# Moving the fp16 high parts of fourteen experts' weights from ScalarE to GpSimd in a fused recurrence and mixture-of-experts kernel

## The chip, the cores and the metric

The kernel runs as one program on all 8 cores of one Trainium2 chip. Each core handles a quarter of the time steps of one of two sequences (256 tokens), and nothing passes between cores. The metric is the device time in microseconds of the slowest core. The engines of a core are TensorE (PE in the profile; PEld is its weight load), VectorE (DVE), ScalarE (ACT), GpSimd (POOL) and SyncE (SP, which here only issues DMAs).

## The reference

Two layers are computed; the second half of the first layer is what the change touches.

```python
# layer 0: gated recurrence over 1024 steps, then a mixture of 14 experts
h   = L0_cond_ref(cond, x, ...)                    # z, r, tanh recurrence; 256 features
logits = h @ gate_w.T;  probs = softmax(logits)
top2_p, top2_i = top_k(probs, 2);  w = top2_p / sum(top2_p)
hh  = gelu(einsum('nd,edf->nef', h, w1) + b1)      # every expert, 256 -> 512
all_out = einsum('nef,efd->ned', hh, w2) + b2      # 512 -> 256
x   = x + clip(h + w[:, 0:1]*out0 + w[:, 1:2]*out1, -100, 100)
# layer 1: modulated 256x256 product, then a ternary-weight gated FFN (256 -> 1024 -> 256)
x   = x + L1_ffn_ref(L1_cond_ref(x, cond, weight), w_gate, w_up, w_down)
```

## The kernel before

Up to about 129 us the kernel solves the recurrence by a fixed-point iteration with scans. From there to about 231 us runs the **expert stage**: all 14 experts for the core's 256 tokens, summed with gate weights that are zero for experts not chosen. Then comes layer 1.

**Two parts of a number.** TensorE multiplies in fp16, and the result must be better than fp16. So each fp32 operand is split into a high part (the value rounded to fp16) and a low part (value minus high part, again fp16). Each product is three products: high x high, low x high and high x low. A weight matrix of an expert is 128x1024 in fp32; each expert has two, w1 (`which` = 0) and w2 (`which` = 1), loaded by one DMA into `main` or `head` (8 slots in turn). The split goes into `w_split_sb`, which holds two experts: expert e uses half e % 2.

**The work of one expert in the stage:**
- high part of w1 and of w2: ScalarE, `high(e, which)`, L710, a copy with scale 64 from fp32 to fp16. It may start when the half of `w_split_sb` is free, that is when expert e-2 has used it: for w1 after `up(e-2)`, for w2 after `down(e-2)`.
- low parts: VectorE, `low(e, which)`, L1070: fp32 weight times 64 minus high part.
- first layer: TensorE, `up(e, half)`, L469, 24 matmuls of 256 columns in two halves.
- gelu: ScalarE, `hidden(e)`, L720, and the high part of its result, L723.
- low part of the hidden values: VectorE, `hidden_low(e)`, L1066.
- second layer: TensorE, `down(e)`, L482, 24 matmuls.
- sum: VectorE, `accumulate(e)`, L1140, twice 128x256, gate times PSUM result plus sum so far.

TensorE's order is down(e), up(e+2), down(e+1), up(e+3) and so on. VectorE's program has for each e from 1 on: `hidden_low(e+1)`, `low(e+1, 1)`, `low(e+3, 0)`, `accumulate(e)`, and then some layer-1 preparation: a reduction over 128x2048 at e = 5, 6, 7 (L1107), and two steps each of making ternary weights, over 128x2048 in fp32, at e = 8 to 12 (L1125, L1127, L1129). ScalarE's has `hidden(e)`, `high(e, 1)`, `high(e+2, 0)`.

**Order and waits.** Every engine runs its own list in the order written, and semaphores join them. `LATER` is the order in which the high parts of experts 2 to 13 are made; `hi_made` counts them, and a low part waits for the count of its own high part (`done_at`). `lo_made` counts the low parts; `up` and `down` of TensorE wait for it, and so do SP's loads into reused slots (experts 10 to 13). Experts 0 and 1 are split earlier, inside the recurrence.

**GpSimd** makes constants at the start, then waits for the end of the recurrence (`loop_done`), multiplies the layer-1 mixing weights (L281, L282), waits for ScalarE's sums of squares (L736) and makes the norm (L284, L287).

Of the kernel before, what the change touches and what calls it, by code (L numbers as in the profile page):

```python
# [6 lines left out]
NB, T, D = 2, 1024, 256  # L7
KD = D // P
NE, FF = 14, 512
# [6 lines left out]
NT = TOK // P  # L16
# [18 lines left out]
W_SCALE = 2.0 ** 6  # L35
# [14 lines left out]
ALU, ACT = mybir.AluOpType, mybir.ActivationFunctionType  # L50
# [7 lines left out]
def build(nc, a):  # L58
    ctx = ExitStack()
    with ctx:  # L60
        def sb(name, shape, dt=F32):
# [23 lines left out]
        w_raw = lambda e, i: cut(raw(e), i * half_words, half_words)  # L85
        w_part = lambda e, i, part: cut(w_split_sb[:, e % 2], (2 * i + part) * half_words, half_words)
# [67 lines left out]
        mix_y, mix_sq = (mix_pair[:, i].rearrange("p (k c) -> p k c", k=KD) for i in range(2))  # L154
# [8 lines left out]
        msum, dnorm, x_max, x_step, x_inv, x_scale, g_step, u_step, h_max, h_step, h_inv, d_step = (  # L163
            cut(room, 8344 + NT * i, NT) for i in range(12))
# [45 lines left out]
        ld_e = [ctx.enter_context(nc.semaphore(f"ld_e{e}")) for e in range(NE)]  # L210
# [8 lines left out]
        LATER = [(2, 0), (3, 0)] + [p for e in range(2, NE) for p in ((e, 1), (e + 2, 0)) if p[0] < NE]  # L219
# [38 lines left out]
        @block.gpsimd  # L258
        def _(pool):
            g = nc.gpsimd  # L260
            g.memset(ident[:], 0.0).then_inc(s["pool_chain"], 1)
            g.memset(ident_bf[:], 0.0).then_inc(s["pool_chain"], 1)
            g.iota(desc_i[:], pattern=[[-1, NE]], base=NE, channel_multiplier=0).then_inc(s["pool_chain"], 1)
            pool.wait_ge(s["pool_chain"], 3)
            for m in (ident, ident_bf):
                g.affine_select(out=m[:], in_=m[:], compare_op=ALU.not_equal, fill=1.0,
                                base=0, pattern=[[-1, P]], channel_multiplier=1).then_inc(s["const_made"], 1)
            g.tensor_copy(desc[:], desc_i[:]).then_inc(s["const_made"], 1)
            g.memset(ones[:], 1.0).then_inc(s["const_made"], 1)
            pool.wait_ge(s["const_made"], 2)  # L270
            g.tensor_scalar(ident_in[:], ident[:], INJECT, None, ALU.mult).then_inc(s["const_made"], 1)
            g.tensor_scalar(ident_half[:], ident[:], INJECT / 2, None, ALU.mult).then_inc(s["const_made"], 1)
            g.memset(mhalf[:], -0.5).then_inc(s["pool_chain"], 1)
            g.memset(round_up[:], ROUND).then_inc(s["pool_chain"], 1)
            g.tensor_scalar(ident_h[:], ident[:], 1.0 / H_SCALE, None, ALU.mult).then_inc(s["const_made"], 1)

            pool.wait_ge(s["ld_small"], 16 * 7)
            pool.wait_ge(s["ld_c"], 16 * 3)
            pool.wait_ge(s["loop_done"], 1)
            for k in range(KD):  # L280
                g.tensor_scalar(mix_y[:, k], mixw[:, k], cond_col[:, k:k + 1], D ** -0.5, ALU.mult, ALU.mult).then_inc(s["mix_chain"], 1)  # L281
            g.tensor_tensor(mix_sq, mix_rows[:], cond_bc[:].unsqueeze(1).broadcast_to([P, NT, D]), ALU.mult).then_inc(s["msq_made"], 1)  # L282
            pool.wait_ge(s["msum_made"], NT)
            g.tensor_scalar(msum[:], msum[:], 1e-8, None, ALU.add).then_inc(s["mix_chain"], 1)  # L284
            pool.wait_ge(s["mix_chain"], KD + 1)
            pool.wait_ge(s["pool_chain"], 5)
            g.tensor_tensor(dnorm[:], msum[:], mhalf[:], ALU.pow).then_inc(s["dnorm_made"], 1)  # L287
# [274 lines left out]
        def _(act):  # L562
            A = nc.scalar.activation
# [137 lines left out]
                act.sem_inc(s["zt_s"], -(END - FIRST))  # L701
                next_limit(act, "limit_act", 1, bodies)

            def high(e, which):
                act.wait_ge(ld_e[e], 16)
                if which:
                    act.wait_ge(s["dn_made"], NT * (e - 1))
                else:
                    act.wait_ge(s["up_made"], 2 * (e - 1))
                A(w_part(e, which, 0), w_raw(e, which), ACT.Copy, scale=W_SCALE).then_inc(s["hi_made"], 1)  # L710

            def hidden(e):
                for half in range(2):
                    act.wait_ge(s["up_made"], 2 * e + half + 1)
                    if e:
                        act.wait_ge(s["hid_made"], e)
                    if e > 1:
                        act.wait_ge(s["dn_made"], NT * (e - 1))
                    for f in (2 * half, 2 * half + 1):
                        A(hid[:, f], p_up[e % 2][half][:, f % 2 * TOK:(f % 2 + 1) * TOK], ACT.Gelu, bias=b1_sb[:, e, f:f + 1],  # L720
                          scale=1.0 / PRE_SCALE).then_inc(s["gelu_made"], 1)
                    act.wait_ge(s["gelu_made"], KF * e + 2 * half + 2)
                    A(hid_hi[:, e % 2, 2 * half:2 * half + 2], hid[:, 2 * half:2 * half + 2], ACT.Copy).then_inc(s["hid32_made"], 1)  # L723
# [4 lines left out]
            act.wait_ge(s["ex_asked"], 1)  # L728
            A(ex[:], dl[:], ACT.Exp).then_inc(s["ex_made"], 1)
            hidden(0)  # L730
            high(*LATER[0])
            hidden(1)
            high(*LATER[1])
            act.wait_ge(s["msq_made"], 1)
            for t in range(NT):
                A(mix_sq[:, t], mix_sq[:, t], ACT.Square, scale=D ** -0.5, accum_out=msum[:, t:t + 1]).then_inc(s["msum_made"], 1)  # L736
            for e in range(2, NE):
                hidden(e)
                if e == 2:
                    act.wait_ge(s["gateT_made"], 1)  # L740
                    A(gateT, p_small[0:NE, P:P + TOK], ACT.Copy).then_inc(s["gateT_copied"], 1)
                high(e, 1)
                if e + 2 < NE:
                    high(e + 2, 0)

            act.wait_ge(s["x_chain"], NT + 4)
            act.wait_ge(s["pool_chain"], 5)
# [12 lines left out]
            for n in range(2 * NT - 1):  # L760
                t, half = n // 2, n % 2
# [527 lines left out]
```

## Time and profile before

| | |
|---|---|
| median of 3 runs | 252.79 us (252.78 to 254.8) |
| the profiled execution | 255.76 us, with a span of 253.5 us on its slowest core (core 2) |
| spans of the 8 cores | 248.8 to 253.5 us |
| busy on core 2: TensorE, VectorE, ScalarE, GpSimd | 199.8, 196.0, 164.3, 6.8 us |
| expert stage on core 2 | from about 132 to 229 us |

A span goes from the first to the last instruction of a core. Durations of single instructions are from the profiled execution; engines pipeline a little, so an instruction may begin before the one ahead of it has ended. "Idle before" gives the time an engine stood before an instruction and what ended it. The granted clock of TensorE is given in parts of full speed.

### The profile page before, as it was taken

The numbers are of one execution on the slowest core, as the hardware profiler recorded it, in microseconds if no ns is written. First come the engines' busy times: TensorE is split into PE (matmuls) and PEld (weight loads), VectorE is DVE, ScalarE is ACT, GpSimd is POOL, SyncE is SP. The second block draws the span as 40 slices with busy tenths as digits, with TensorE's granted clock in tenths as the row PEclk, the third lists the DMA queues.
The fourth block names the chain that finished last, engine by engine and source line by source line (L and its number), as shares of the span: only waits on it lengthen the run. The fifth ranks groups of instructions, "written<-read, shape, count | busy, mean of one in ns | idle before, by whom it ended". The sixth has DMA issues, their size and how long they took to land.

```text
span 253.5 us, 4567 instructions; the slowest of 8 cores (248.8 to 253.5 us)
## 1 busy us (share of the span) xinstructions
PE 199.8 (79%) x1397; PEld 149.2 (59%) x1398; DVE 196.0 (77%) x356; ACT 164.3 (65%) x307; POOL 6.8 (3%) x21
## 2 busy tenths in 40 slices
PE   0385799994999967755349799999999999964834
PEld 0283466663888834423137676888888888742322
DVE  0067789999798999999946737666999999996392
ACT  3236878882988887764658875677777777610640
POOL 5000000000000000000003020000000000000000
PEclk9999999999999999999957988888888888888675
DMA  5999920000492000000008995445100000000001
GB/s 159 260 322 353 332 98 0 3 1 0 133 261 109 0 1 0 3 0 0 1 4 229 282 310 175 143 129 171 61 0 0 3 0 4 1 0 0 0 0 41
DMA packets 4946, 22.75 MB, mean 90 GB/s; under 512 B 1198, under 2 KB 1596, under 8 KB 2748
## 3 DMA queue, kind: packets, MB, share of 16 engines
q1 hardware_dynamic: 4492, 22.47, 28.4%
q8 instruction: 11, 0.18, 0.3%
q14 instruction: 11, 0.09, 0.1%
q10 hardware_dynamic: 432, 0.01, 0.1%
HBM read 22.21 MB, written 0.26 MB: 89 GB/s over the span
## 4 chain that ended last, share of the span: by engine, by line
PE 55%; DVE 17%; issue 12%; ACT 10%; DMA 4%; DVEq 1%; ACTq 1%; PEldq 0%
PE bank L300 17%; PE bank L482 16%; PE bank L469 14%; DMA real<-in_real 4%; PE bank L295 3%; ACT room L627 2%; DVE room L920 2%; ACT room L720 1%; PE bank L383 1%; DVE room L995 1%; DVE room L926 1%; DVE room L1066 1%; DVE state L840 1%; DVE room L1204 1%; PE bank L414 1%
## 5 line engine op out<-in xcount | busy, mean ns | idle before, releaser
L482 PE MATMUL bank<-w_split_sb,room 128*128 128x256 f16 x336 | 46.0, 303 | 4.2 <-DVE w_split_sb L1070 2.3
L482 PEld LDWEIGHTS bank<-w_split_sb,room 128*128 128x128 f16 x336 | 35.9, 108 | 12.4 <-issue 5.3
L300 PE MATMUL bank<-parts 128*128 128x256 f16 x192 | 29.0, 307 | 14.4 <-ACT parts L577 7.0
L469 PE MATMUL bank<-hT_hi,w_split_sb 128*128 128x256 f16 x224 | 39.4, 307 | 0.0
L627 ACT ACTIVATE room<-bank,vb_act 128x256 f32<-128x256 f32 x72 | 30.2, 475 | 13.3 <-PE bank L300 13.0
L720 ACT ACTIVATE room<-bank,b_sb 128x256 f32<-128x256 f32 x56 | 23.4, 467 | 17.6 <-PE bank L469 14.8
L300 PEld LDWEIGHTS bank<-parts 128*128 128x128 f16 x192 | 20.5, 109 | 19.6 <-issue 15.6
L300 PE MATMUL bank<-room,parts 128*128 128x256 f16 x144 | 21.5, 272 | 8.0 <-DVE room L1000 8.0
L469 PEld LDWEIGHTS bank<-hT_hi,w_split_sb 128*128 128x128 f16 x224 | 24.5, 110 | 5.0
L295 PE MATMUL bank<-pre,ident_in 128*128 128x512 f16 x72 | 23.8, 385 | 4.4 <-DVE room L926 4.4
L1066 DVE TENSOR_TENSOR room<-room 128x1024 f16<-128x1024 f32 x14 | 17.1, 1221 | 11.0 <-ACT room L723 11.0
L469 PE MATMUL bank<-hT_lo,w_split_sb 128*128 128x256 f16 x112 | 24.5, 305 | 0.0
L300 PEld LDWEIGHTS bank<-room,parts 128*128 128x128 f16 x144 | 13.4, 97 | 17.8 <-issue 11.7
L300 PE MATMUL bank<-state,parts 128*128 128x256 f16 x160 | 23.5, 278 | 0.0
L1070 DVE SCALAR_TENSOR_TENSOR w_split_sb<-main,w_split_sb 128x1024 f16<-128x1024 f32 x16 | 19.2, 1219 | 1.5 <-ACT w_split_sb L710 1.5
L840 DVE TENSOR_TENSOR_SCAN state<-keep,taken 128x515 f16<-128x515 f16 x16 | 19.6, 1228 | 0.1
L723 ACT ACTIVATE room<-room 128x512 f16<-128x512 f32 x28 | 17.6, 630 | 2.6
L300 PEld LDWEIGHTS bank<-state,parts 128*128 128x128 f16 x160 | 16.0, 100 | 5.1 <-issue 0.6
L710 ACT ACTIVATE w_split_sb<-main 128x1024 f16<-128x1024 f32 x16 | 16.3, 1040 | 0.0
L920 DVE TENSOR_TENSOR_SCAN room<-room 128x515 f32<-128x515 f32 x12 | 14.7, 1227 | 0.7
L469 PEld LDWEIGHTS bank<-hT_lo,w_split_sb 128*128 128x128 f16 x112 | 12.3, 110 | 2.6
L1140 DVE SCALAR_TENSOR_TENSOR room<-bank,room 128x256 f32<-128x256 f32 x28 | 12.2, 477 | 0.7 <-PE bank L482 0.5
(181 smaller groups left out, 285.5 us busy)
## 6 DMA issues: line engine op xcount, KB each, us to landing
main<-in_w SPq DMA_DIRECT2D x10, 1024.0 KB, 10.9
head<-in_w SPq DMA_DIRECT2D x4, 1024.0 KB, 8.3
head<-in_pairs SPq DMA_DIRECT2D x5, 512.0 KB, 9.3
pre<-in_wgT SPq DMA_DIRECT2D x1, 1024.0 KB, 13.1
pre<-in_wuT SPq DMA_DIRECT2D x1, 1024.0 KB, 15.7
pre<-in_wdT SPq DMA_DIRECT2D x1, 1024.0 KB, 19.2
head<-in_uw SPq DMA_DIRECT2D x1, 768.0 KB, 13.4
x_res<-in_x_res SPq DMA_DIRECT2D x1, 256.0 KB
```

The costliest lines, as they stand in the source:

```text
L295: mm(sums(gt, n)[:], weights[:], pre[:, part, gt, n % NBL], start=(part == pieces[0]), stop=True, skip_group_check=True)
L300: last = mm(sum_m(gt, n, m), weights[:, gt, k, m * P:(m + 1) * P], values[:, k], start=(first and k + m == 0), stop=True, skip_group_check ...
L469: last = mm(p_up[e % 2][half][:, f % 2 * TOK:(f % 2 + 1) * TOK], w1_part(e, part)[:, k, f * P:(f + 1) * P], states[:, k], start=(i + k == ...
L482: last = mm(p_dn(e, t), values[:, e % 2, f, t * P:(t + 1) * P], w2_part(e, part)[:, f], start=(i + f == 0), stop=(i == 2 and f == KF - 1), ...
L627: last = A(values[:, n % of, m], sum_m(gt, n, m), ACT.Tanh, bias=vb_act[:, gt * KD + m:gt * KD + m + 1], scale=0.5 / SUM_SCALE)
L710: A(w_part(e, which, 0), w_raw(e, which), ACT.Copy, scale=W_SCALE).then_inc(s["hi_made"], 1)
L720: A(hid[:, f], p_up[e % 2][half][:, f % 2 * TOK:(f % 2 + 1) * TOK], ACT.Gelu, bias=b1_sb[:, e, f:f + 1], scale=1.0 / PRE_SCALE).then_inc(s ...
L723: A(hid_hi[:, e % 2, 2 * half:2 * half + 2], hid[:, 2 * half:2 * half + 2], ACT.Copy).then_inc(s["hid32_made"], 1)
L840: V.tensor_tensor_scan(flat(state16[:, n % NBL])[:, 0:SPAN], flat(keep16[:, n % 3])[:, 0:SPAN], flat(taken16[:, n % 2])[:, 0:SPAN], 0.0, A ...
L920: V.tensor_tensor_scan(flat(state32[:, n % NBL])[:, 0:SPAN], flat(keep[:, n % 3])[:, 0:SPAN], flat(taken[:, n % 2])[:, 0:SPAN], 0.0, ALU.m ...
L1066: V.tensor_tensor(hid_lo[:, e % 2], hid, hid_hi[:, e % 2], ALU.subtract).then_inc(s["hid_made"], 1)
L1070: V.scalar_tensor_tensor(out=w_part(e, which, 1), in0=w_raw(e, which), scalar=W_SCALE, in1=w_part(e, which, 0), op0=ALU.mult, op1=ALU.subt ...
```

## The change

The 24 high parts of experts 2 to 13 are made by GpSimd with a `tensor_scalar` (times 64, fp16 out) instead of by ScalarE with an activation; waits, order and the count `hi_made` are kept. Four of them stand ahead of the mixing products, the other 20 behind them and ahead of the norm. ScalarE's squares (L736) move from behind expert 1 to ahead of expert 5.

```diff
+            def high(e, which):
+                pool.wait_ge(ld_e[e], 16)
+                if which:
+                    pool.wait_ge(s["dn_made"], NT * (e - 1))
+                else:
+                    pool.wait_ge(s["up_made"], 2 * (e - 1))
+                g.tensor_scalar(w_part(e, which, 0), w_raw(e, which), W_SCALE, None, ALU.mult).then_inc(s["hi_made"], 1)
+
             pool.wait_ge(s["loop_done"], 1)
+            for p in LATER[:4]:
+                high(*p)
             for k in range(KD):
                 g.tensor_scalar(mix_y[:, k], mixw[:, k], cond_col[:, k:k + 1], D ** -0.5, ALU.mult, ALU.mult).then_inc(s["mix_chain"], 1)
             g.tensor_tensor(mix_sq, mix_rows[:], cond_bc[:].unsqueeze(1).broadcast_to([P, NT, D]), ALU.mult).then_inc(s["msq_made"], 1)
+            for p in LATER[4:]:
+                high(*p)
             pool.wait_ge(s["msum_made"], NT)
...
-                A(w_part(e, which, 0), w_raw(e, which), ACT.Copy, scale=W_SCALE).then_inc(s["hi_made"], 1)
...
             hidden(0)
-            high(*LATER[0])
             hidden(1)
-            high(*LATER[1])
-            act.wait_ge(s["msq_made"], 1)
-            for t in range(NT):
-                A(mix_sq[:, t], mix_sq[:, t], ACT.Square, scale=D ** -0.5, accum_out=msum[:, t:t + 1]).then_inc(s["msum_made"], 1)
             for e in range(2, NE):
+                if e == 5:
+                    act.wait_ge(s["msq_made"], 1)
+                    for t in range(NT):
+                        A(mix_sq[:, t], mix_sq[:, t], ACT.Square, scale=D ** -0.5, accum_out=msum[:, t:t + 1]).then_inc(s["msum_made"], 1)
                 hidden(e)
...
-                high(e, 1)
-                if e + 2 < NE:
-                    high(e + 2, 0)
```

GpSimd's list from the end of the recurrence on was, before (`room` holds the mixing weights and norms):

```order
L281 TENSOR_SCALAR room<-mixw,cond_col 128x256 [waits ld_small,ld_c,loop_done]
L281 TENSOR_SCALAR room<-mixw,cond_col 128x256
L282 TENSOR_TENSOR room<-mix_rows,cond_bc 128x512
L284 TENSOR_SCALAR room<-room 128x2 [waits msum_made]
L287 TENSOR_TENSOR room<-room,mhalf 128x2 [waits mix_chain,pool_chain]
```

The same place in the changed kernel, the first nine rows (lines are the changed kernel's; `ld_e` is a weight load):

```order
L283 TENSOR_SCALAR w_split_sb<-main 128x1024 [waits ld_small,ld_c,loop_done,ld_e2,up_made]
L283 TENSOR_SCALAR w_split_sb<-main 128x1024 [waits ld_e3,up_made]
L283 TENSOR_SCALAR w_split_sb<-main 128x1024 [waits ld_e2,dn_made]
L283 TENSOR_SCALAR w_split_sb<-main 128x1024 [waits ld_e4,up_made]
L291 TENSOR_SCALAR room<-mixw,cond_col 128x256 x2
L292 TENSOR_TENSOR room<-mix_rows,cond_bc 128x512
L283 TENSOR_SCALAR w_split_sb<-main 128x1024 [waits ld_e3,dn_made]
L283 TENSOR_SCALAR w_split_sb<-head 128x1024 [waits ld_e5,up_made]
L283 TENSOR_SCALAR w_split_sb<-main 128x1024 [waits ld_e4,dn_made]
```

24 copies now stand in a list that had five instructions; w1 copies wait for `up_made`, w2 copies for `dn_made`, in turn, and the two norm instructions come after all of them.

ScalarE's list around experts 2 and 3 was, before:

```order
L741 ACTIVATE room<-bank 14x256 [waits gateT_made]
L710 ACTIVATE w_split_sb<-main 128x1024 [waits ld_e2,dn_made]
L710 ACTIVATE w_split_sb<-main 128x1024 [waits ld_e4,up_made]
L720 ACTIVATE room<-bank,b_sb 128x256 [waits up_made,hid_made,dn_made]
L720 ACTIVATE room<-bank,b_sb 128x256
L723 ACTIVATE room<-room 128x512 [waits gelu_made]
L720 ACTIVATE room<-bank,b_sb 128x256 [waits up_made,hid_made,dn_made]
```

and is now, at the same place (L744 is the L741 of before, L724 the L720, L727 the L723):

```order
L744 ACTIVATE room<-bank 14x256 [waits gateT_made]
L724 ACTIVATE room<-bank,b_sb 128x256 [waits up_made,hid_made,dn_made]
L724 ACTIVATE room<-bank,b_sb 128x256
L727 ACTIVATE room<-room 128x512 [waits gelu_made]
L724 ACTIVATE room<-bank,b_sb 128x256 [waits up_made,hid_made,dn_made]
```

The two copies between experts are gone from ScalarE. The lists of TensorE, VectorE and SyncE are as before.

## Rows read from the trace of the kernel before

**Rows 1.** The cores: span, and mean granted TensorE clock.

```profile
core 2: 253.5 us, clock 0.885
core 7: 252.0 us, clock 0.951
```

**Rows 2.** Stretches of core 2: start:end, length, busy by engine, granted clock, DMA.

```profile
157.00:182.00 25.00, 25.00 (x193) 20.71 (x191) 17.48 (x22) 18.55 (x31) 0.00 (x0) 0.81 0.43 136
182.00:217.00 35.00, 35.00 (x269) 29.06 (x268) 34.58 (x36) 26.62 (x45) 0.00 (x0) 0.81 0.01 1
```

**Rows 3.** Stretches of core 7; PE, PEld, DVE, ACT, POOL, then granted clock.

```profile
182.00:217.00 35.00, 29.20 (x261) 24.85 (x258) 34.58 (x38) 23.65 (x42) 0.00 (x0) 1.00 0.01 1
217.00:231.00 14.00, 9.20 (x56) 6.78 (x56) 10.89 (x18) 3.33 (x7) 0.00 (x0) 0.88 0.00 0
```

**Rows 4.** Timeline of VectorE on core 2: start us, us, instruction, [idle before].

```profile
158.01 1.23 DVE L1066 TENSOR_TENSOR room<-room 128x1024 f16<-128x1024 f32 x1 [0.88 <-ACT room L723]
...
196.66 1.22 DVE L1066 TENSOR_TENSOR room<-room 128x1024 f16<-128x1024 f32 x1
197.79 2.35 DVE L1070 SCALAR_TENSOR_TENSOR w_split_sb<-main,w_split_sb 128x1024 f16<-128x1024 f32 x2
...
217.10 1.22 DVE L1066 TENSOR_TENSOR room<-room 128x1024 f16<-128x1024 f32 x1
...
222.68 1.22 DVE L1066 TENSOR_TENSOR room<-room 128x1024 f16<-128x1024 f32 x1
```

**Rows 5.** Groups of the page: xcount, busy us, mean ns, idle before and releaser.

```profile
L482 PE MATMUL bank<-w_split_sb,room 128*128 128x256 f16 x336 | 46.0, 303 | 4.2 <-DVE w_split_sb L1070 2.3
...
L710 ACT ACTIVATE w_split_sb<-main 128x1024 f16<-128x1024 f32 x16 | 16.3, 1040 | 0.0
```

**Rows 6.** Waits of VectorE, 139 to 231 us: us in total, times, longest.

```profile
DVE room L1066 <- ACT room L723: 11.0, 7, 2.6
DVE w_split_sb L1070 <- ACT w_split_sb L710: 1.5, 1, 1.5
```

**Rows 7.** Groups of GpSimd's instructions.

```profile
L281 POOL TENSOR_SCALAR room<-mixw,cond_col 128x256 f32<-128x256 f32 x2 | 1.0, 482 | 128.6 <-DVEq L1050 128.5
...
L272 POOL TENSOR_SCALAR ident_half<-ident 128x128 f16<-128x128 f32 x1 | 0.5, 527 | 0.1
...
L273 POOL MEMSET mhalf<- 128x2 f32 x1 | 0.1, 99 | 0.1
```

**Rows 8.** Timeline of core 2, 133 to 136.2 us, VectorE and GpSimd.

```profile
133.03 0.19 DVE L1074 TENSOR_SCALAR room<-bank 128x28 f32<-128x28 f32 x1 [2.21 <-DVEq L215]
...
134.18 1.26 POOL L282 TENSOR_TENSOR room<-mix_rows,cond_bc 128x512 f32<-128x512 f32 x1
...
134.81 0.67 DVE L1080 TENSOR_TENSOR room<-room 128x28 f32<-128x28 f32 x1
...
135.87 0.19 DVE L1082 TENSOR_TENSOR room<-room 128x28 f32<-128x28 f32 x1
```

**Rows 9.** Single lines on core 0: duration ns min/median/max, first and last start.

```profile
L281 POOL TENSOR_SCALAR room<-mixw,cond_col x2: 485/510/536, 133.3 to 133.9; 128x256 f32<-128x256 f32 x2
...
L1076 DVE TENSOR_TENSOR room<-room x1: 189/189/189, 133.9 to 133.9; 128x28 f32<-128x28 f32 x1
```

**Rows 10.** Groups of VectorE's instructions, 139 to 231 us.

```profile
L1140 DVE SCALAR_TENSOR_TENSOR room<-bank,room 128x256 f32<-128x256 f32 x28 | 12.2, 477 | 0.7 <-PE bank L482 0.5 <-DVE room L1156 0.2
...
L1107 DVE TENSOR_REDUCE room<-pre 128x1 f32<-128x2048 f32 x3 | 6.8, 2276 | 0.0
...
L1127 DVE TENSOR_SCALAR pre<-pre 128x2048 f32<-128x2048 f32 x3 | 3.7, 1224 | 0.2
```

**Rows 11.** Timeline of VectorE on core 7.

```profile
135.63 0.19 DVE L1074 TENSOR_SCALAR room<-bank 128x28 f32<-128x28 f32 x1 [2.20 <-DVEq L215]
```

**Rows 12.** Timeline of TensorE on core 7.

```profile
217.90 2.78 PE L482 MATMUL bank<-w_split_sb,room 128*128 128x256 f16 x24 [1.26 <-DVE w_split_sb L1070]
223.48 4.45 PE L482 MATMUL bank<-w_split_sb,room 128*128 128x256 f16 x24 [2.81 <-DVE w_split_sb L1070]
```

More of the change, by code:

```diff
@@ L702, in _ @@
                 next_limit(act, "limit_act", 1, bodies)
[L704 to L709, printed above, removed]
-                A(w_part(e, which, 0), w_raw(e, which), ACT.Copy, scale=W_SCALE).then_inc(s["hi_made"], 1)
             def hidden(e):
```

## The prediction

> **What bounds the kernel now.** Only the expert stage changes. The list of cores shows core 2 as the slowest at 253.5 us, with the lower mean clock; core 7 ends at 252.0 [rows 1]. The table of stretches says why. On core 2 TensorE is granted 0.81 of full speed and is busy in every microsecond from 157 to 217 [rows 2]. On core 7 it is granted 1.00 and is idle for 5.8 of the 35 us from 182 to 217 [rows 3]. VectorE is busy for 34.58 of these 35 us on both. So from about 182 us VectorE has no room: on core 2 TensorE just covers it, on core 7 it sets the pace itself. ScalarE, whose work is taken away, is busy for 26.62 of the 35.
>
> I call **body e** the piece of VectorE's program that begins with the low part of expert e+1's hidden values (L1066): that, two weight splits (L1070), two accumulations (L1140), then in bodies 5 to 7 a reduction (L1107), in 8 to 12 two ternary steps (L1125 to L1129). The starts of L1066 on core 2 give the pace [rows 4]: bodies 2 to 7 take (196.66 - 158.01)/6 = 6.44 us, bodies 8 to 10 (217.10 - 196.66)/3 = 6.81, body 11 takes 5.58.
>
> **What the change takes away.** 24 copies of 1.04 us leave ScalarE (16 of them in [rows 5]), 25 us in all, some 2 us per body. That is worth nothing on core 2 where TensorE is never idle. VectorE's waits for ScalarE are 11.0 us for gelu results, which come at TensorE's pace, and one of 1.5 us for a copy [rows 6]; TensorE stands for 4.2 us in all ahead of L482, 2.3 of it for a weight split [rows 5], and that one is late because VectorE has no gap ahead of it: the last L1066 starts without a wait [rows 4]. I put the gain at 0; all of the 4.2 us is its upper bound. The squares on ScalarE move to expert 5, into time that the copies left. The moved work issues no DMA; SP's loads of experts 10 to 13 wait for a split of VectorE and drift with it, some experts ahead of their use. The two small weight-norm instructions queue behind all copies on GpSimd, but VectorE asks for them only after the last accumulation, so they are hidden unless GpSimd itself is late.
>
> **What it adds: a copy on GpSimd.** No row has it at 128x1024. The nearest [rows 7]: a tensor_scalar over 256 columns took 0.48 us, a two-column memset 0.10; (0.48 - 0.10)/256 is 1.49 ns per column, so 0.10 + 1024 x 1.49 ns = 1.63 us, and four times the row is 1.93. The copy's own form (one constant, fp16 out) took 0.53 over only 128 columns; times eight that would be 4.2, but 0.53 at 128 beside 0.48 at 256 columns looks like a fixed part. Below, I take ScalarE's 1.04, as no row shows GpSimd faster. I choose 1.7, near the first two. Two copies then fill 3.4 us of a body, so GpSimd alone does not become the bound.
>
> **What it adds: a shared way into the buffer.** The trace shows GpSimd and VectorE holding each other up. In the routing chain VectorE's small two-input instructions take 0.19 us, as L1082; but L1080, begun while GpSimd ran L282, took 0.67 and ended at 135.48, 0.04 after L282's end at 135.44 [rows 8]. The other way round, on core 0 the second of GpSimd's two L281 took 536 ns where the first took 485; VectorE's two-input L1076 ran undisturbed at 189 ns at that moment [rows 9]. So whoever starts second waits. The Trainium skill has the same rule ("SBUF — State Buffer", section "Who interferes with whom"): a VectorE instruction with two SBUF inputs, or in a two-port mode, and a GpSimd instruction that reads SBUF exclude each other for a whole instruction. The row of L1080 agrees.
>
> L1066 and both L1070 have two inputs in SBUF: three at a pitch of 1.13 to 1.14 us (197.79 - 196.66 in [rows 4]) are 3.42 per body. The ternary steps pass 2048 fp32 columns in 1.22 us [rows 10], twice the rate of L1066's 1024, so I count them as users of the second way too: 2.4 per body. The accumulations (2 x 0.48, one operand from PSUM) and the reduction (2.28) [rows 10] I take to be free of it.
>
> A body then takes at least VectorE's time on the shared way plus the larger of 3.4 us of copies and the rest of VectorE's work. The ends of TensorE's groups ask for the copies up to an expert ahead, so one is nearly always waiting when VectorE lets go, and the accumulations run beside it: I take this well-packed sum. The badly packed one lets nothing overlap.
>
> Start: the first two copies meet the routing chain and the first L1066; each can hold VectorE for up to 1.7 us, and L1080's 0.48 is no longer lost: +1.5 (0 to 2.9). Body 1: the mixing products (2 x 0.48 + 1.26 us) now come between copies, beside TensorE's base product: +0.5 (0 to 2.2). Bodies 2 to 7: 3.42 + 3.4 = 6.82 against 6.44, +0.38 x 6 = +2.3; badly packed, 7.78 in the three without and 10.06 in the three with a reduction, +14.9. Bodies 8 to 10: 3.42 + 2.4 + 3.4 = 9.22 against 6.81, +7.2; badly packed 10.18, +10.1. Body 11, with L1066, one split and one copy: 2.28 + 2.4 + 1.7 = 6.38 against 5.58, +0.8 (to 1.8). Body 12 has no copy left: 0.
>
> That is +12.3 us on core 2's schedule, 31.9 badly packed. Core 7 starts the stage 135.63 - 133.03 = 2.60 us later than core 2 [rows 8, 11] and made that up by its clock. Where the shared way sets the pace it can't; it becomes the slowest and adds 2.6, together +14.9. From the profiled execution's 255.76 us (span 253.5 and 2.3 around it) that is 270.7; that execution lies 2.97 above the median of 252.79, so on the median 267.7, say **268 us**.
>
> The skill's price of a copy stands apart: "GPSIMD Engine Reference", section "Elementwise — side-by-side cycle accounting", has 1.8 cycles per element at best, an estimate of 1.54 us for 1024 columns at the 1.2 GHz of "Trainium Kernel Development and Optimization", section "NeuronCore Architecture". The whole would be some 3 us lower by it; no row here has this width.
>
> **The rivals.** *Short copies* of 1.04 us: bodies 2 to 7 fit, 8 to 10 take 3.42 + 2.4 + 2.1 = 7.9 (+3.3), the start 0.7: +4, 257 us. For it: ScalarE's pace; against: 1.49 ns per column.
>
> *Badly packed, or GpSimd the bound.* 31.9 + 2.6 more give 287. At 4.2 us per copy bodies would take 3.42 + 8.4 = 11.8, the ternary ones 14.2: 6 x 5.4 + 3 x 7.4 = +54, 307 us. For it: the 0.53 us row. TensorE's waits would grow as well: on core 7, 24 matmuls took 4.45 us after a wait of 2.81, but 2.78 after one of 1.26 [rows 12], and the granted clock of that stretch was 0.88 [rows 3].
>
> *No holding up that counts* (the other side). If a copy with one input leaves VectorE's reads alone, GpSimd has 3.4 us of work in 6.4, all hidden, and core 2 stays bound by TensorE at 0.81: 252.8 us. It decides if L1070 keeps its pace while a copy runs. Against it stands L1080; for it, that the instruction that held it had two inputs.
>
> *Faster*: no holding up, and TensorE's 4.2 us ahead of L482 close: 248.6 us. Against it: VectorE's gapless run before the last of these waits.
>
> **How the numbers follow.** About 1% is what a measurement of this kernel can tell from no change, 250.3 to 255.3 us. Forecast (copies of 1.5 to 1.93 us, well to mostly badly packed): 258 to 282, chance 0.68. Short copies: 0.09. Badly packed or worse, over 282: 0.09. Nothing that counts: 0.11. Faster: 0.03. So faster 0.03, same 0.11, slower 0.86. Leaving out the worst and the faster case, the range is 252.5 to 282; the likeliest case's own is 258 to 282.
>
> **What the changed profile would show.** Copies on GpSimd of about 1.7 us, some longer where they wait for VectorE; L1066, L1070 and ternary steps no longer all at 1.22 us, some near 2 to 3; bodies 8 to 10 at 9 us, bodies 2 to 7 near 7; TensorE idle in every body, on core 2 too; ScalarE 25 us less busy. The forecast is wrong if L1070's mean stays at 1.22 us, if an undisturbed copy takes 1.0 or over 2.5 us, or if core 2's TensorE is still busy throughout from 157 to 217 us.

## The result, and the profile of the changed kernel

The changed kernel takes **264.34 us** (median of 4 runs, 263.19 to 264.51), the kernel before 253.8 in the same comparison (252.78 to 256.75): ratio **1.042**, 95% interval 1.035 to 1.049. The forecast was 268. The profiled executions lie 8.75 us apart, 264.51 against 255.76.

The list of cores and the table of stretches of the changed kernel (columns as in [rows 1 to 3]; first core 2, then core 7):

```profile
core 2: 261.1 us, clock 0.873
core 6: 262.3 us, clock 0.933
core 7: 260.8 us, clock 0.939
```

```profile
157.00:182.00 25.00, 24.57 (x188) 20.14 (x186) 20.52 (x22) 11.35 (x26) 24.98 (x9) 0.81 0.39 131
182.00:217.00 35.00, 31.62 (x238) 25.36 (x236) 34.68 (x32) 14.22 (x30) 31.78 (x11) 0.81 0.00 1
...
182.00:217.00 35.00, 27.63 (x218) 22.51 (x217) 34.68 (x32) 11.31 (x24) 30.46 (x11) 0.90 0.00 1
```

Against [rows 2, 3]: core 2's TensorE, which was busy throughout, now stands for 3.4 of the 35 us from 182 to 217, at the same clock of 0.81. VectorE is as full as before on both cores. ScalarE is down from 26.62 to 14.22 us, and GpSimd, which did nothing there, is busy for 31.78. All eight cores end between 259.3 and 262.3 us, whatever clock they were granted.

The page now shows core 6, the last to end. On that core the chain of waits was PE 43% and DVE 23% before. The chain and the groups that answer to [rows 5] (columns as there) are now as follows; the last two lines are TensorE's group on core 6 before and on core 2 now:

```profile
DVE 33%; PE 28%; issue 17%; ACT 8%; POOL 7%; DMA 4%; DVEq 1%; ACTq 1%; POOLq 0%
...
L283 POOL TENSOR_SCALAR w_split_sb<-main 128x1024 f16<-128x1024 f32 x16 | 50.2, 3149 | 138.2 <-PE bank L481 135.8
L494 PE MATMUL bank<-w_split_sb,room 128*128 128x256 f16 x336 | 43.9, 293 | 16.3 <-DVE w_split_sb L1070 13.7
L724 ACT ACTIVATE room<-bank,b_sb 128x256 f32<-128x256 f32 x56 | 23.2, 466 | 47.1 <-DVE room L1066 28.0
...
L482 PE MATMUL bank<-w_split_sb,room 128*128 128x256 f16 x336 | 40.5, 279 | 10.1 <-DVE w_split_sb L1070 8.2
...
L494 PE MATMUL bank<-w_split_sb,room 128*128 128x256 f16 x336 | 47.1, 308 | 9.0 <-DVE w_split_sb L1070 6.5
```

The new copy L283 takes 3.1 us, its waits for VectorE included, and not 1.7. TensorE's wait ahead of its matmuls for VectorE's splits grew on core 6 from 8.2 to 13.7 us, and on core 2 from 2.3 [rows 5] to 6.5. VectorE hardly waits for a copy to be delivered; its waits on core 6 and, in the last line, on core 2 (columns as in [rows 6]):

```profile
DVE room L1066 <- ACT room L727: 3.0, 3, 2.2
DVE w_split_sb L1070 <- POOL w_split_sb L283: 0.8, 1, 0.8
...
DVE room L1066 <- ACT room L727: 6.7, 5, 2.2
```

VectorE's waits for gelu results have shrunk on core 2 from 11.0 us [rows 6] to 6.7, and on core 6 from 8.0 to 3.0: part of this slack is used up. Instead its instructions are longer. The timelines of core 7, VectorE and then GpSimd (start us, us, instruction):

```profile
176.66 2.02 DVE L1066 TENSOR_TENSOR room<-room 128x1024 f16<-128x1024 f32 x1
178.61 1.21 DVE L1070 SCALAR_TENSOR_TENSOR w_split_sb<-head,w_split_sb 128x1024 f16<-128x1024 f32 x1
179.74 2.05 DVE L1070 SCALAR_TENSOR_TENSOR w_split_sb<-main,w_split_sb 128x1024 f16<-128x1024 f32 x1
181.72 0.86 DVE L1140 SCALAR_TENSOR_TENSOR room<-bank,room 128x256 f32<-128x256 f32 x2
182.50 2.27 DVE L1107 TENSOR_REDUCE room<-pre 128x1 f32<-128x2048 f32 x1
```

```profile
176.57 2.76 POOL L283 TENSOR_SCALAR w_split_sb<-main 128x1024 f16<-128x1024 f32 x1
179.31 3.14 POOL L283 TENSOR_SCALAR w_split_sb<-head 128x1024 f16<-128x1024 f32 x1
182.42 9.22 POOL L283 TENSOR_SCALAR w_split_sb<-main 128x1024 f16<-128x1024 f32 x3
```

L1066 begins just after a copy does and takes 2.02 us, not 1.22. The L1070 at 178.61 runs beside the last part of the same copy and takes its usual 1.21. The copy at 179.31 begins while that L1070 runs and is longer for it, and the next L1070 is held again. So a copy holds VectorE for some 0.83 us, and not for its own 2.77.

The starts of L1066 on core 2 (they answer to [rows 4]) and the gaps worked out from all 14 starts on two cores:

```profile
159.25 1.75 DVE L1066 TENSOR_TENSOR room<-room 128x1024 f16<-128x1024 f32 x1 [0.87 <-ACT room L727]
...
200.29 1.91 DVE L1066 TENSOR_TENSOR room<-room 128x1024 f16<-128x1024 f32 x1
...
224.57 1.22 DVE L1066 TENSOR_TENSOR room<-room 128x1024 f16<-128x1024 f32 x1
...
231.00 1.22 DVE L1066 TENSOR_TENSOR room<-room 128x1024 f16<-128x1024 f32 x1
```

| us | core 2 before | after | change | core 7 before | after | change |
|---|---|---|---|---|---|---|
| first two L1066 | 9.13 | 10.40 | +1.27 | 9.14 | 10.41 | +1.27 |
| body 1 | 9.33 | 8.47 | -0.86 | 7.56 | 6.90 | -0.66 |
| bodies 2 to 4 | 19.49 | 19.50 | +0.01 | 16.72 | 18.45 | +1.73 |
| bodies 5 to 7 | 19.16 | 21.54 | +2.38 | 19.15 | 22.47 | +3.32 |
| bodies 8 to 10 | 20.44 | 24.28 | +3.84 | 20.46 | 24.19 | +3.73 |
| body 11 | 5.58 | 6.43 | +0.85 | 5.58 | 6.42 | +0.84 |
| sum | 83.13 | 90.62 | +7.49 | 78.61 | 88.84 | +10.23 |

In bodies 2 to 4 core 2 loses nothing: TensorE at 0.81 sets its pace, 6.30 us. Core 7 goes there from 5.24 us per body to 5.85, about two copies. From body 5 on both lose time, roughly in portions of 0.83: core 7 loses 0.94 us more than core 2 in bodies 5 to 7, and the two lose about the same behind them.

### The profile page after: what moved, and what is told of

The parts are those of the page before. It is cut to its first block, busy times and chain, and to the rows that moved or that the text cites. A ratio compares the mean times of both kernels' runs of the same rounds, so it can differ in the third digit from the quotient of the medians.

```text
span 262.3 us, 4567 instructions; the slowest of 8 cores (259.3 to 262.3 us)
## 1 busy us (share of the span) xinstructions
PE 193.2 (74%) x1397; PEld 144.7 (55%) x1398; DVE 210.9 (80%) x356; ACT 140.8 (54%) x283; POOL 84.7 (32%) x45
## 3 DMA queue, kind: packets, MB, share of 16 engines
q1 hardware_dynamic: 4492, 22.47, 25.5%
## 4 chain that ended last, share of the span: by engine, by line
DVE 33%; PE 28%; issue 17%; ACT 8%; POOL 7%; DMA 4%; DVEq 1%; ACTq 1%; POOLq 0%
PE bank L312 17%; DVE w_split_sb L1070 8%; POOL w_split_sb L283 6%; PE bank L494 4%; DMA real<-in_real 4%; DVE room L1066 4%; PE bank L307 3%; DVE room L1107 2%; ACT room L639 2%; DVE room L1140 2%; DVE room L920 1%; POOL room L291 1%; PE bank L395 1%; DVE room L995 1%; DVE room L926 1%
## 5 line engine op out<-in xcount | busy, mean ns | idle before, releaser
L283 POOL TENSOR_SCALAR w_split_sb<-main 128x1024 f16<-128x1024 f32 x16 | 50.2, 3149 | 138.2 <-PE bank L481 135.8
L494 PE MATMUL bank<-w_split_sb,room 128*128 128x256 f16 x336 | 43.9, 293 | 16.3 <-DVE w_split_sb L1070 13.7
L724 ACT ACTIVATE room<-bank,b_sb 128x256 f32<-128x256 f32 x56 | 23.2, 466 | 47.1 <-DVE room L1066 28.0
L494 PEld LDWEIGHTS bank<-w_split_sb,room 128*128 128x128 f16 x336 | 34.3, 105 | 25.6 <-issue 19.5
L312 PE MATMUL bank<-parts 128*128 128x256 f16 x192 | 30.3, 317 | 14.0 <-ACT parts L589 6.6
L481 PE MATMUL bank<-hT_hi,w_split_sb 128*128 128x256 f16 x224 | 35.0, 281 | 0.0
L283 POOL TENSOR_SCALAR w_split_sb<-head 128x1024 f16<-128x1024 f32 x8 | 24.0, 3006 | 6.3 <-PE bank L494 6.3
L481 PEld LDWEIGHTS bank<-hT_hi,w_split_sb 128*128 128x128 f16 x224 | 22.6, 102 | 3.2
L1070 DVE SCALAR_TENSOR_TENSOR w_split_sb<-main,w_split_sb 128x1024 f16<-128x1024 f32 x16 | 24.3, 1536 | 0.1
L1066 DVE TENSOR_TENSOR room<-room 128x1024 f16<-128x1024 f32 x14 | 20.9, 1492 | 3.2 <-ACT room L727 3.0
L481 PE MATMUL bank<-hT_lo,w_split_sb 128*128 128x256 f16 x112 | 22.1, 280 | 0.0
L727 ACT ACTIVATE room<-room 128x512 f16<-128x512 f32 x28 | 17.6, 630 | 2.6
```

The costliest lines, as they stand in the source:

```text
L283: g.tensor_scalar(w_part(e, which, 0), w_raw(e, which), W_SCALE, None, ALU.mult).then_inc(s["hi_made"], 1)
L312: last = mm(sum_m(gt, n, m), weights[:, gt, k, m * P:(m + 1) * P], values[:, k], start=(first and k + m == 0), stop=True, skip_group_check ...
L481: last = mm(p_up[e % 2][half][:, f % 2 * TOK:(f % 2 + 1) * TOK], w1_part(e, part)[:, k, f * P:(f + 1) * P], states[:, k], start=(i + k == ...
L494: last = mm(p_dn(e, t), values[:, e % 2, f, t * P:(t + 1) * P], w2_part(e, part)[:, f], start=(i + f == 0), stop=(i == 2 and f == KF - 1), ...
L1066: V.tensor_tensor(hid_lo[:, e % 2], hid, hid_hi[:, e % 2], ALU.subtract).then_inc(s["hid_made"], 1)
L1070: V.scalar_tensor_tensor(out=w_part(e, which, 1), in0=w_raw(e, which), scalar=W_SCALE, in1=w_part(e, which, 0), op0=ALU.mult, op1=ALU.subt ...
```

## The experiments

Ratios are against the kernel before, run on the same chip, with 95% intervals.

**The copy alone and beside VectorE.** Ahead of the kernel's own work, GpSimd makes copies of several forms, first alone and then beside a row of VectorE instructions of one kind.

```
+cp = lambda i, w=1024: g.tensor_scalar(out16(i, w), src[:, 0:w], W_SCALE, None, ALU.mult)
+cp(0); cp(1); cp(2); cp(3, 512); cp(4, 256); cp(5, 128)
+g.tensor_scalar(out16(6), src, parts[:, 0:1], 1.0, ALU.mult, ALU.mult)
...
+two = lambda i: V.tensor_tensor(o16(i), fa, fb, ALU.subtract)       # 128x1024
+one = lambda i: V.tensor_scalar(obf(i), room[:, 0:2048], -1.0, None, ALU.max)
+red = lambda i: V.tensor_reduce(room[:, 12288 + i:12289 + i], room[:, 0:2048], X, ALU.add)
```

> The kernel before with a prelude on GpSimd and VectorE ahead of all work: copies of 1024, 512, 256 and 128 columns while VectorE stands; four copies beside eight two-input subtractions of 1024 columns; beside six fp32 tensor_scalars of 2048; four memsets beside six subtractions; three copies beside 36 subtractions of 28 columns. Its total time says nothing; its outputs are those of the kernel before. Theory A (the two engines take turns inside a copy): a copy alone takes 1.6 us; beside subtractions it takes 1.6 plus 1.14 for each subtraction that gets in, 2.8 or 3.9, and a held subtraction takes 1.2 + 0.8 = 2.0, never more; a 28-column subtraction is held for at most 0.8. Theory B (a copy is slow by itself and keeps the way for its whole length): a copy alone takes 2.8, a held subtraction up to 1.2 + 2.8 = 4.0. Memsets, which read nothing, leave the subtractions at 1.22 in both. Theory C (no interference, GpSimd is just slow): a copy alone takes 2.8 or more and all subtractions 1.22.

GpSimd's groups while VectorE is idle (count, busy us, mean ns):

```profile
L266 POOL TENSOR_SCALAR parts<-parts 128x1024 f16<-128x1024 f32 x3 | 8.3, 2775 | 1.5 <-DVE room L792 1.5
L266 POOL TENSOR_SCALAR parts<-parts 128x512 f16<-128x512 f32 x1 | 1.5, 1487 | 0.0
L269 POOL TENSOR_SCALAR parts<-parts 128x1024 f16<-128x1024 f32 x1 | 1.1, 1121 | 0.0
...
L266 POOL TENSOR_SCALAR parts<-parts 128x128 f16<-128x128 f32 x1 | 0.5, 527 | 0.0
```

The copy of the change, with its factor given as a constant, takes 2.77 us alone: 2.5 ns per column and 0.2 us ((2775 - 527)/896 ns). That refutes the idea that a 1.6 us copy is suspended by VectorE. The same columns with the factor read from an SBUF column take 1.12 us.

Beside VectorE, the timeline; the last five rows are two-input subtractions of 28 columns beside a copy, a dense probe of when the way is free:

```profile
25.32 1.22 DVE L795 TENSOR_TENSOR room<-room 128x1024 f16<-128x1024 f32 x1
25.44 3.73 POOL L266 TENSOR_SCALAR parts<-parts 128x1024 f16<-128x1024 f32 x1 [9.34 <-DVE room L797]
26.46 2.06 DVE L795 TENSOR_TENSOR room<-room 128x1024 f16<-128x1024 f32 x1
28.44 1.21 DVE L795 TENSOR_TENSOR room<-room 128x1024 f16<-128x1024 f32 x1
...
40.70 2.05 DVE L796 TENSOR_SCALAR room<-room 128x2048 bf16<-128x2048 f32 x1
...
53.39 2.77 POOL L266 TENSOR_SCALAR parts<-parts 128x1024 f16<-128x1024 f32 x1 [0.15 <-POOL parts L266]
53.40 2.29 DVE L797 TENSOR_REDUCE room<-room 128x1 f32<-128x2048 f32 x1 [2.79 <-POOL parts L266]
...
71.65 2.81 POOL L266 TENSOR_SCALAR parts<-parts 128x1024 f16<-128x1024 f32 x1 [3.55 <-DVE room L795]
71.73 1.02 DVE L823 TENSOR_TENSOR room<-room 128x28 f32<-128x28 f32 x1
72.68 0.17 DVE L823 TENSOR_TENSOR room<-room 128x28 f32<-128x28 f32 x1
...
74.42 2.76 POOL L266 TENSOR_SCALAR parts<-parts 128x1024 f16<-128x1024 f32 x1
74.44 1.05 DVE L823 TENSOR_TENSOR room<-room 128x28 f32<-128x28 f32 x1
```

A copy that begins while a subtraction runs waits for all of it: 3.73 is 2.77 and 0.96. The subtraction behind it is held for 0.84 us (2.06 against 1.22), and the third runs free while the copy goes on. The small subtractions show the hold directly: one is stuck for 1.02 us, and once it ends at 72.75, 1.1 us after the copy began, those that follow take 0.17 us through the rest of the copy. The one-input instruction over 2048 columns, the ternary steps' kind, is held too (2.05 against 1.22). The reduction is not, nor does it lengthen the copy. So theory B had the copy's length right but not the hold, which it put at up to 4.0 us for a held subtraction; theory A had the hold about right but not the length. Beside the four memsets the six subtractions took 6.90 us in all, their usual pace. The Trainium skill ("SBUF — State Buffer", section "Who interferes with whom") lets whoever issues first have the shared pair for the whole instruction. Here that holds for VectorE's instructions; this copy lets go 1.7 us before its end, and the measurement decides.

**Copies that nobody reads, and writes alone.** In the first kernel ScalarE makes all high parts as before, while GpSimd makes 24 copies of the same size in a spare buffer at the same points. In the second each such copy is replaced by two memsets. Both keep the change's later place of the squares.

```
+A(w_part(e, which, 0), w_raw(e, which), ACT.Copy, scale=W_SCALE).then_inc(s["hi_made"], 1)
-g.tensor_scalar(w_part(e, which, 0), w_raw(e, which), W_SCALE, None, ALU.mult).then_inc(s["hi_made"], 1)
+g.tensor_scalar(spare[:, 1024:1536].bitcast(F16), spare[:, 0:1024], W_SCALE, None, ALU.mult)...
# second kernel, in place of the last line
+g.memset(spare[:, 0:1024], 1.0)
+g.memset(spare[:, 1024:1536].bitcast(F16), 1.0)...
```

> ScalarE makes the 24 high parts as in the kernel before; GpSimd makes 24 copies of the same size, at the same waits as in the changed kernel, from a spare 128x1024 piece into another that nobody reads. Theory A (VectorE is held up by copies on the shared way): as slow as the changed kernel or nearly, 260 to 264 us, with L1070 at a mean of 1.5 us. Rival (VectorE and TensorE wait because GpSimd delivers the parts late): like the kernel before, 253 to 254 us, with L1070 at 1.22 or its delays hidden.

> As the run with copies that nobody reads, but each copy is replaced by two memsets, of 128x1024 fp32 and of 128x1024 fp16, which write and read nothing. Theory A, the shared way being one of reading: 253 to 254 us and L1070 at 1.22. If writing shares the way too, or GpSimd's activity as such slows the core: 257 us or more and L1070 over 1.35. The ternary steps, which write through two ports at once if at all, are the ones that could still be held: less than 1 us in sum.

The unread copies take 264.45 us, ratio 1.042 (1.040 to 1.044): the whole loss, though nothing waits for them. The sum is the same, its parts are not: on core 7 bodies 2 to 4 lose 0.59 us there and 1.73 in the changed kernel, bodies 8 to 10 lose 5.01 and 3.73. The memsets take 254.34, ratio 1.003 (1.000 to 1.007). The group of splits on core 7 with the copies and then with the memsets, and three rows of its body 8 with the memsets:

```profile
L1089 DVE SCALAR_TENSOR_TENSOR w_split_sb<-main,w_split_sb 128x1024 f16<-128x1024 f32 x16 | 23.4, 1482 | 0.1
...
L1090 DVE SCALAR_TENSOR_TENSOR w_split_sb<-main,w_split_sb 128x1024 f16<-128x1024 f32 x16 | 20.0, 1271 | 0.7 <-ACT w_split_sb L729 0.7
...
200.96 1.73 DVE L1145 TENSOR_SCALAR pre<-pre,room 128x2048 f32<-128x2048 f32 x1
202.80 1.86 DVE L1147 TENSOR_SCALAR pre<-pre 128x2048 f32<-128x2048 f32 x1
...
203.53 2.02 POOL L289 MEMSET parts<- 128x1024 f16 x1
```

The splits nearly keep their pace beside memsets. Two ternary steps do not (1.29 and 1.23 us before), nor does the memset beside the second (0.95 elsewhere), and this body takes 8.35 us where it took 7.28 in the kernel before. So late delivery costs nothing in sum, and GpSimd's writes some 1 us, beside ternary steps. The rest of the loss comes with what the copies do and the memsets do not: they read.

**Each copy in four pieces.**

```
-g.tensor_scalar(w_part(e, which, 0), w_raw(e, which), W_SCALE, None, ALU.mult)...
+for i in range(4):
+    last = g.tensor_scalar(cut(w_part(e, which, 0), 256 * i, 256), cut(w_raw(e, which), 256 * i, 256), ...)
```

> The changed kernel with each copy cut into four of 256 columns. Theory A with a hold of 0.8 us that belongs to a stretch of some 512 columns inside a copy: a hold falls to 0.4 us or less, but there are more of them, and VectorE gets in up to four times per copy, so a copy takes 2.5 to 5 us. If the number of holds stays, the loss is halved: 258 to 260 us. If each piece holds anew, or GpSimd becomes the bound by being suspended more often: 264 to 272. Theory B (whole-instruction holds) gives the large gain: VectorE's mean for L1070 below 1.35.

280.89 us, ratio 1.106 (1.104 to 1.109), worse than either expectation. GpSimd's and VectorE's timeline on core 2:

```profile
170.55 0.84 POOL L284 TENSOR_SCALAR w_split_sb<-main 128x256 f16<-128x256 f32 x1
171.37 1.36 POOL L284 TENSOR_SCALAR w_split_sb<-main 128x256 f16<-128x256 f32 x1
...
172.84 1.33 DVE L1072 SCALAR_TENSOR_TENSOR w_split_sb<-main,w_split_sb 128x1024 f16<-128x1024 f32 x1 [0.82 <-POOL w_split_sb L284]
176.62 1.33 DVE L1072 SCALAR_TENSOR_TENSOR w_split_sb<-head,w_split_sb 128x1024 f16<-128x1024 f32 x1 [2.45 <-POOL w_split_sb L284]
```

The hold shrinks with the piece (1.33 against 1.22 us), but each piece that meets a VectorE instruction waits for it, 1.36 against 0.84. The cut itself costs time as well: eight pieces at a pitch of 0.82 us (171.37 - 170.55) are 6.6 us, where two whole copies are 5.5, as each piece pays the fixed 0.2 us anew. With three such waits of 0.52 they fill the whole body, 8.08 us between two L1068 (the hidden low part here), and VectorE waits 27.8 us for copies. Here GpSimd did become the bound.

**Half of the copies each.** The first 12 of the 24 on GpSimd and the rest on ScalarE, then the reverse.

```
+ON_POOL = LATER[:12]        # the other kernel: LATER[12:]
+ON_ACT = [p for p in LATER if p not in ON_POOL]
```

> The first 12 of the 24 copies (those read up to body 5) on GpSimd, the other 12 on ScalarE as before. Theory H: a copy holds VectorE for 0.83 us at its start and that costs only where VectorE sets the pace; then the gaps between the hidden low parts on a core at the full clock change as in the changed kernel up to body 5 (+1.41, -0.14, -0.66, +0.52, +0.60, +0.61, +1.65, in sum +4.0 us) and are those of before after it: 255.5 to 257.5 us. Theory U: every copy costs the same wherever it stands (10.5 us / 24), which would give 12/24 of the loss, 259.0 us.

> The last 12 copies (read in bodies 6 to 11) on GpSimd, the first 12 on ScalarE. Theory H: the gaps of before up to body 5, and from there those of the changed kernel (+0.83, +0.83, +1.24, +1.68, +0.83, +0.84, in sum +6.25 us): 259 to 261 us. Theory U: half the loss, 259.0 us. Together with the first half: by H the second half loses about 3 us more than the first, by U the two lose the same.

256.9 us, ratio 1.011 (1.007 to 1.015), and 261.48 us, ratio 1.028 (1.018 to 1.038). The second half costs more than twice what the first does, as theory H has it, and a little more than it gave. The gaps of the second on core 7 show where: bodies 5 to 7 gained 3.1 us and not 1.7, as GpSimd already copies for later bodies there.

**The factor from a column.** The short form of the first experiment, 1.12 us alone, in the changed kernel.

```
-g.tensor_scalar(w_part(e, which, 0), w_raw(e, which), W_SCALE, None, ALU.mult)...
+g.tensor_scalar(w_part(e, which, 0), w_raw(e, which), w_sc[:], 1.0, ALU.mult, ALU.mult)...
```

> The changed kernel with the copy's factor read from a column of 64s and not given as a constant: alone such a copy took 1.12 us and not 2.77. Theory H (what costs is the hold at the copy's start, some 0.83 to 1.0 us in either form): VectorE's held instructions still at 2.0 us or a little more, 260.5 to 265 us; in bodies 2 to 4 GpSimd no longer sets the pace (5.24 and not 5.84 on a core at the full clock), which is worth up to 2 us there. Theory L (what costs is the length of the copy): 253.8 to 257 us.

260.53 us, ratio 1.024 (1.014 to 1.034): nearer to H than to L, at H's lower end. GpSimd on core 7:

```profile
176.34 2.56 POOL L285 TENSOR_SCALAR w_split_sb<-head,w_sc 128x1024 f16<-128x1024 f32 x1 [0.63 <-PE bank L497]
178.96 2.00 POOL L285 TENSOR_SCALAR w_split_sb<-main,w_sc 128x1024 f16<-128x1024 f32 x1
181.58 1.12 POOL L285 TENSOR_SCALAR w_split_sb<-main,w_sc 128x1024 f16<-128x1024 f32 x1 [0.62 <-PE bank L497]
```

Bodies 3 and 4 on core 7 are back at 5.24 us, so that part of the loss was the copies' length. GpSimd now waits for work between copies, and some of them fall beside VectorE's free instructions: VectorE's busy time on the slowest core is 203.6 us, where it was 210.9 and before 196.0, so the 0.83 us are lost some 9 times and not 18. That nearly every copy would still cost its hold was H's mistake; how many do depends on when the copies start, and so on their length too.

**VectorE's lost time put back without GpSimd.** The kernel before, with a memset of 0.67 us on VectorE behind each split.

```
 V.scalar_tensor_tensor(out=w_part(e, which, 1), in0=w_raw(e, which), scalar=W_SCALE, in1=w_part(e, which, 0), ...)
+V.memset(spare[:, 0:736], 1.0)...
```

> The kernel before (ScalarE copies, GpSimd idle) with a memset of 736 columns on VectorE behind each of the 24 low parts, about 0.63 us each by the 1.76 us of 2048 columns, 15 us in all: as much as VectorE's busy time grew in the changed kernel (196.0 to 210.9). Theory H: the loss is VectorE's time and nothing else; 260 to 265 us. If the loss came from GpSimd's turns in another way (late copies, TensorE, the transfers): below 258 us.

265.52 us, ratio 1.043 (1.032 to 1.054), with VectorE busy for 209.8 us. That is 0.5 us more than theory H allowed. About as much lost VectorE time, and no GpSimd, gives about the same loss.

**VectorE relieved.** The first ternary step goes to ScalarE and the others to bodies 10 to 12, once in the kernel before and once in the changed one.

```
+A(w, w, ACT.Identity, bias=round_up[:], scale=wscale[:, e - 10:e - 9]).then_inc(s["wq_a"], 1)   # e in 10, 11, 12
-V.tensor_scalar(w, w, wscale[:, i:i + 1], ROUND, ALU.mult, ALU.add).then_inc(s["wq_chain"], 1)
```

> The kernel before, with the first of the three ternary steps of the last layer's weights (three instructions of 1.28 us, L1125) moved from VectorE to ScalarE and the other six in bodies 10 to 12, so that bodies 8 and 9 have none. Theory H (VectorE sets the pace of bodies 8 and 9, and ScalarE has idle time there): bodies 8 and 9 fall from 7.26 and 6.52 to TensorE's pace, 6.30 on a core at the low clock and 5.24 at the full one, body 10 stays: 1.2 us less on a low core, up to 3.3 on a full one; 250.5 to 252.9 us, likeliest 252.4. If VectorE is not what these bodies wait for: 253.8, or more where ScalarE's three instructions hold up the gelu.

> The same move in the changed kernel. Theory H: bodies 8 and 9, which take 8.60 and 8.19 us on a core at the low clock with two held low parts and two ternary steps, fall to TensorE's 6.30 or to two copies' length, 5.84 to 6.25; 4 us less, and more is got back than in the kernel before: 259.5 to 261.5 us. If the copies' lateness sets these bodies and not VectorE's time: 263.5 to 264.5.

252.6 us, ratio 0.9965 (0.994 to 0.999), and 259.24 us, ratio 1.021 (1.015 to 1.027), 5.1 us below the changed kernel and a little below the 259.5 that theory H gave as its least. Body 8 of the relieved kernel before falls from 7.26 to 5.42 us, but body 9 does not fall: it takes 6.78, as ScalarE is now full there. Its timeline on core 3:

```profile
201.84 2.08 ACT L750 ACTIVATE pre<-pre,round_up,room 128x2048 f32<-128x2048 f32 x1
...
206.99 1.23 DVE L1072 TENSOR_TENSOR room<-room 128x1024 f16<-128x1024 f32 x1 [2.49 <-ACT room L723]
```

The step costs ScalarE 2.08 us ahead of the gelu, and the next hidden low part waits 2.49 for it. With the copies gone from ScalarE the same move brings bodies 8 and 9 to 5.84 and 6.30 on the slowest core. The first of these kernels is the only one here below the kernel before, by a third of a per cent.

## Why the prediction came out as it did

*The bound, and the gain of freeing ScalarE.* That VectorE has no room from 182 us on held; the filler shows it. The gain was put at 0, and nothing shows one: the kernel with unread copies, in which ScalarE keeps all its copies, takes the same time. Body 1 did become 0.66 to 0.86 us shorter, where +0.5 was forecast: VectorE's one wait for a copy of ScalarE [rows 6], which falls there, is gone. But in the kernel with unread copies body 1 takes the same 6.90 us on core 7, as VectorE comes to it 1.3 us later and finds ScalarE's copy made. So this is not the worth of a free ScalarE.

*The price of a copy failed.* 1.7 us was forecast, 2.77 measured, over the 2.5 that the prediction had named as a sign of being wrong. The step that went wrong was the reading of two rows: it took 0.48 us for 256 columns [rows 7] as the slope and set aside 0.53 for 128 as "a fixed part". The two are different forms. The constant's form costs 2.5 ns per column, and the discarded row was the copy's own. Its eightfold, 4.2, was too much as well, since 0.2 us of it is fixed. The Trainium skill's 1.8 cycles per element ("GPSIMD Engine Reference", section "Elementwise — side-by-side cycle accounting"), an estimate of 1.54 us, fits neither form: 1.12 and 2.77 were measured.

*Holding for the whole instruction failed for the copy.* The sign and the place were right: L1066, L1070 and the ternary steps are held, reductions are not, and VectorE's instructions make GpSimd wait to their end. But a copy holds VectorE for 0.83 to 1.0 us at its start. The two errors offset each other: with whole-instruction holds and 2.77 us, the prediction's own sum for bodies 2 to 10 would be 3.42 + 5.54 = 8.96 and 3.42 + 2.4 + 5.54 = 11.36 us, 6 x 2.52 + 3 x 4.55 = 28.8 us more than before; measured on core 2 were 6.2. With the other terms as forecast that is some 287 us, above the range. So it was luck that the time came out within it: a copy that was put too short was taken to hold for too long.

*Term by term on core 2.* Start: +1.5 forecast, +1.27 measured. Body 1: +0.5, -0.86. Bodies 2 to 7: +2.3, +2.39, but for another reason, nothing in three bodies and +0.8 in each of the other three. Bodies 8 to 10: +7.2, +3.84; this is the term that was mis-sized, since each of the two copies holds for 0.83 us and not 1.7. Body 11: +0.8, +0.85. For the start and body 11, too, the size came out right with a hold of the wrong length. In sum +12.3 forecast, +7.49 measured.

*Another core becomes the slowest.* The +2.6 us failed. They were forecast from core 7, which ends 0.3 us before core 2. They rested on its late start in one execution, 2.60 us behind core 2; in the changed kernel's execution its first L1066 begins only 0.52 behind (140.90 against 140.38). Core 6 does end last, 1.2 us after core 2, but at the last L1066 it is 0.48 us ahead of it (230.52 against 231.00), so that this arises behind the expert stage. The idea behind the term held in part: from the first L1066 to the last core 7 gained 4.52 us on core 2 before and gains 1.78 now.

*From the profiled execution to the median.* The 2.97 us taken off were too much: the profiled executions differ by 8.75 us, the medians by 10.5, and the changed kernel's profiled execution lies only 0.17 above its median. For the profiled execution 270.7 us was forecast and 264.51 measured, 6.2 too much; that the 268 is only 3.7 off comes from the 2.97, and is luck again. Core 7 lost 10.23 and core 2, at 0.81, only 7.49. Part of the lost VectorE time is hidden where the clock is low, and the changed kernel's cores end alike at either clock.

*Its signs.* ScalarE is busy for 140.8 us on the slowest core against 164.3, near the 25 less. Bodies 5 to 7 are near 7 us as forecast; bodies 8 to 10 are at 8.1 and not 9. TensorE stands idle on core 2, but not in bodies 2 to 4.

## What to carry to other kernels

Price an operation from a row of its own form, operand kinds included, before its width; two forms of one instruction differed here by a factor of 2.5. A copy moved to an idle engine still costs the engine that it holds up, here VectorE. What it costs is the time held there, where that engine sets the pace; the copy's own length counts for how many of its instructions are met. Where work has to go to GpSimd beside a full VectorE, put it in the stretch where VectorE still waits for something else: twelve copies cost 1.1% there, and the twelve later ones 2.8%.

## What the runs showed of the hardware that was not expected

GpSimd's tensor_scalar from fp32 to fp16 over 128x1024 takes 2.77 us with a constant factor and 1.12 us with the factor from an SBUF column. The constant's form holds VectorE's two-input instructions and ternary steps only for about the first 1.0 us. Why it lets go so early stays open: no run looked inside the instruction. Cutting it into four makes each piece pay 0.2 us of its own and, where it meets a VectorE instruction, wait some 0.5, and cost more (1.106) than the holds that it shortened. GpSimd's memsets over as many columns left VectorE's two-input instructions alone but not two ternary steps (1.73 and 1.86 us against 1.29 and 1.23); in all they cost next to nothing (1.003).
